# Cross-attention and block-quantised FFN: the rounding offset carried through the transposes, layer norm sums on ScalarE, new orders

**Profile.** How to read it: one execution, slowest core, us unless ns; L and a number is a source line. 1 busy time by engine, 2 the same in 40 slices (tenths; PEclk the granted TensorE clock), 3 DMA queues, 4 the chain that set the end, 5 groups by cost and what they waited for, 6 DMA issues and landing times.

```text
span 159.6 us, 2383 instructions; the slowest of 8 cores (152.7 to 159.6 us)
## 1 busy us (share of the span) xinstructions
PE 134.0 (84%) x859; PEld 78.2 (49%) x859; DVE 115.6 (72%) x156; ACT 85.8 (54%) x156; POOL 24.4 (15%) x44
## 2 busy tenths in 40 slices
PE   0998999999999979249969998989956999498791
PEld 0345999996655944143424555535422643233340
DVE  6460448998789999088959999994089979999000
ACT  3504426148489879507889799278229753213111
POOL 8000031067020962000710300000000000000000
PEclk9999999999999999857999999999997899879999
DMA  6889999999961899700022500002400900788921
GB/s 140 255 258 364 244 338 304 325 306 259 310 220 14 187 276 331 126 4 0 0 66 66 131 0 4 0 0 57 79 0 10 253 0 2 183 211 125 256 85 66
DMA packets 27971, 23.36 MB, mean 146 GB/s; under 512 B 21355, under 2 KB 21739, under 8 KB 27192
## 3 DMA queue, kind: packets, MB, share of 16 engines
q1 hardware_dynamic: 27960, 23.21, 55.5%
HBM read 16.38 MB, written 2.10 MB: 116 GB/s over the span
## 4 chain that ended last, share of the span: by engine, by line
SPq 22%; DMA 22%; DVE 19%; PE 17%; issue 12%; ACT 4%; POOL 2%; DVEq 0%
DMA xin<-in_x 13%; SPq L282 8%; SPq L295 8%; PE proj_ps L899 7%; DVE q_top L1094 5%; DVE q_val L1123 5%; DMA hqT<-q_val 4%; DMA wpT<-q_val 4%; PE fc_ps L883 3%; PE attn_ps L899 3%; DVE q_val L1149 2%; DVE bn L1207 2%; DVE bn L1159 2%; PE turn_ps L766 1%; POOL var L425 1%
## 5 line engine op out<-in xcount | busy, mean ns | idle before, releaser
L883 PE MATMUL fc_ps<-wfcT,xqT 128*128 128x512 bf16 x128 | 32.5, 391 | 4.8 <-ACT fc_ps L576 4.6
L883 PEld LDWEIGHTS fc_ps<-wfcT,xqT 128*128 128x128 bf16 x128 | 12.3, 99 | 20.2 <-issue 5.0
L589 ACT ACTIVATE hid<-fc_ps 128x1024 f32<-128x1024 f32 x16 | 16.2, 1015 | 9.5 <-DVE q_val L1123 6.1
L766 PE MATMUL turn_ps<-identb,q_val 128*128 128x128 bf16 x144 | 14.6, 226 | 7.5 <-DVE q_val L1123 5.4
L899 PE MATMUL proj_ps<-wpT,hqT 128*128 128x512 bf16 x64 | 16.9, 408 | 4.6 <-DMA hqT<-q_val 3.8
L1094 DVE TENSOR_REDUCE q_top<-hid 128x64 f32<-128x2048 f32 x8 | 18.1, 2280 | 2.1 <-ACT hid L589 1.9
L1123 DVE SCALAR_TENSOR_TENSOR q_val<-w_in,q_mid 128x1024 bf16<-128x1024 f32 (+1 forms) x14 | 18.9, 1371 | 0.1
L1123 DVE SCALAR_TENSOR_TENSOR q_val<-hid,q_mid 128x1024 bf16<-128x1024 f32 (+1 forms) x12 | 18.7, 1570 | 0.0
L1094 DVE TENSOR_REDUCE q_top<-w_in 128x64 f32<-128x2048 f32 x7 | 15.9, 2276 | 2.9 <-DMA w_in<-in_w_fc 2.9
L766 PEld LDWEIGHTS turn_ps<-identb,q_val 128*128 128x128 bf16 x144 | 10.3, 102 | 13.0 <-DVE q_val L1123 7.3
L899 PE MATMUL attn_ps<-wpT,hqT 128*128 128x512 bf16 x64 | 15.1, 379 | 0.0
(11 more groups left out here) (103 smaller groups left out, 206.7 us busy)
## 6 DMA issues: line engine op xcount, KB each, us to landing
w_in<-in_w_fc SPq DMA_DIRECT2D x16, 256.0 KB, 13.9
w_in<-in_w_proj SPq DMA_DIRECT2D x4, 1024.0 KB, 15.2
out<-x SPq DMA_DIRECT2D x8, 256.0 KB, 2.8
hid<-in_WkT SPq DMA_DIRECT2D x1, 1024.0 KB, 8.5
x<-in_WqN SPq DMA_DIRECT2D x1, 1024.0 KB, 9.8
xin<-in_x SPq DMA_DIRECT2D x2, 512.0 KB, 11.5
x<-in_WvT SPq DMA_DIRECT2D x1, 1024.0 KB, 15.6
hqT<-in_WoT SPq DMA_DIRECT2D x1, 1024.0 KB, 16.9
```

What stands on the lines that cost most here:

```text
L589: nc.scalar.activation(hid[T % HID_RING][:, u * blocks:(u + 1) * blocks, :], fc_ps[u][:, :].rearrange("p (b j) -> p b j", j=BLK), ACT.Gelu ...
L766: nc.tensor.matmul(turn_ps[k % 2][:, j * P:(j + 1) * P], q_val[:, i % Q_RING, col:col + P], identb[:, :], start=(j == 0), stop=False, skip ...
L883: mm = nc.tensor.matmul(bank, xqT[:, T, c, :], wfcT[:, c, cols], start=False, stop=(c == KC - 1), skip_group_check=T in SEEDED)
```

**Timings so far.**

- time, median of 3 (lowest to highest): 162.22 us (162.14 to 162.65)
- profiled execution: its time: 161.58 us
- profiled execution: span of its slowest core: 159.6 us
- spans of the eight cores: 152.7 to 159.6 us
- TensorE busy (matmul): 134.0 us, 84% of the span
- VectorE busy: 115.6 us, 72%
- ScalarE busy: 85.8 us, 54%
- GpSimd busy: 24.4 us, 15%
- read from HBM / written: 16.38 MB / 2.10 MB
- VectorE busy in 20 us stretches from 0: 9.1, 16.1, 18.2, 14.5, 17.9, 13.3, 18.6, 7.9
- TensorE busy in the same stretches: 14.8, 19.7, 18.5, 14.9, 17.6, 17.2, 17.0, 14.2
- granted TensorE clock in the same stretches: 1.00, 1.00, 1.00, 0.83, 1.00, 1.00, 0.88, 0.93

**Computes.**

```python
def block_quant(v, m_bits, bk):          # m_bits = 3, bk = 32, along the last axis
    vb = v.reshape(*lead, K // bk, bk)
    amax = jnp.max(jnp.abs(vb), axis=-1, keepdims=True)
    e = jnp.floor(jnp.log2(jnp.maximum(amax, tiny)))
    scale = jnp.exp2(e - m_bits)
    return (jnp.round(vb / scale) * scale).reshape(v.shape)

def lowprec_linear(x, w, b, m_bits, bk):
    return jnp.einsum('bsk,nk->bsn', block_quant(x, m_bits, bk), block_quant(w, m_bits, bk)) + b

def ffn(x):                              # 512 -> 2048 -> 512
    h = jax.nn.gelu(lowprec_linear(x, w_fc, b_fc, 3, 32), approximate=False)
    return lowprec_linear(h, w_proj, b_proj, 3, 32)

x = x + xattn(layernorm(x), ctx, mask)   # one head, 77 keys
x = x + ffn(layernorm(x))
```

**Change tried.** The hidden activations are no longer freed of their middle before they are turned. All eight are turned by DMA as they are, with the offset in them, and the offset leaves at the end of each tile's second linear by one product of the negated, turned middles (`hid_away`, twice 64 rows) with the sums of w_proj over each block of 32 (`wp_sums`, a bf16 high part and a remainder), which TensorE makes once per half of w_proj. The other jobs that DMA turns (`LESSENED`) still have the middle subtracted on VectorE. Of x, jobs 1 to 3, and of w_proj, job 2, move from TensorE to DMA as well; the jobs that DMA turns are 15 instead of 9. For six of eight tiles ScalarE makes the second layer norm's sum (with the copy out of the attention's bank) and its sum of squares; two tiles keep the statistics on VectorE. The order of the loads, of `STREAM` and of each engine's list is new.

```diff
-DMA_TURNED = (
-    ("wp", 0), ("wp", 1), ("hid", 0), ("wp", 3), ("hid", 3), ("hid", 4), ("hid", 5), ("hid", 6), ("hid", 7),
+DMA_TURNED = (
+    ("wp", 0), ("wp", 1), ("x", 1), ("hid", 0), ("wp", 2), ("x", 2), ("wp", 3), ("hid", 1), ("x", 3), ("hid", 2),
+    ("hid", 3), ("hid", 4), ("hid", 5), ("hid", 6), ("hid", 7),
 )
+LESSENED = [job for job in DMA_TURNED if job[0] != "hid"]
+SUMMED = (0, 2, 3)
...
@@ SyncE: a hidden job is turned as soon as block_sum has written it
-                sp.wait_ge(q_less, less_through(job, half or 0))
+                if job in LESSENED:
+                    sp.wait_ge(q_less, less_through(job, half or 0))
+                else:
+                    sp.wait_ge(q_sum, sums_through(job, half or 0))
...
@@ SyncE: loads
+            sp.dma_start(xin[0][:, 0:2, :], x_g[0][:, 0:2, :]).then_inc(x_ahead, 16)
             sp.dma_start(wq, WqN).then_inc(wq_loaded, 16)
-            sp.dma_start(xin[0][:, 0:2, :], x_g[0][:, 0:2, :]).then_inc(x_ahead, 16)
+            load_weights(1)
             sp.dma_start(xin[0][:, 2:TILES, :], x_g[0][:, 2:TILES, :]).then_inc(x_loaded[0], 16)
-            load_weights(1)
+            sp.dma_start(mask_in[0][:, :], mask_g[0]).then_inc(mask_loaded[0], 16)
+            sp.dma_start(wv, WvT).then_inc(wv_loaded, 16)
             load_weights(2)
-            sp.dma_start(wv, WvT).then_inc(wv_loaded, 16)
-            sp.dma_start(mask_in[0][:, :], mask_g[0]).then_inc(mask_loaded[0], 16)
+            sp.dma_start(wo, WoT).then_inc(wo_loaded, 16)
+            sp.dma_start(xin[1][:, :, :], x_g[1]).then_inc(x_loaded[1], 16)
...
             load_weights(3)
-            sp.dma_start(wo, WoT).then_inc(wo_loaded, 16)
...
             load_weights(4)
-            sp.dma_start(xin[1][:, :, :], x_g[1]).then_inc(x_loaded[1], 16)
...
@@ ScalarE
             def middle_away(job):
+                if kind == "hid":
+                    need(act, proj_done, n - HQT_RING + 1)
+                    act.wait_ge(turned, k + 1)
+                    nc.scalar.activation(hid_away[:, n % HQT_RING, :], turn_ps[k % 2][:, 0:P], ACT.Copy, scale=-1.0)\
+                        .then_inc(turned_out, 1)
+                    return
...
+            def sums_away(p):
...
+                nc.scalar.activation(wp_sums[r, :], turn_ps[k % 2][r, :], ACT.Copy).then_inc(sums_high, 1)
...
+                nc.scalar.activation(sums_raw[r, :], turn_ps[k % 2][r, :], ACT.Copy).then_inc(turned_out, 1)
...
             def attn_out(T):
...
-                nc.scalar.activation(x1[g][:, t, :], av_banks[t % 2][:, :], ACT.Copy).then_inc(av_out, 1)
+                if T // 2 in SUMMED:
+                    o = nc.scalar.activation(x1[g][:, t, :], av_banks[t % 2][:, :], ACT.Copy, accum_out=sum2[:, T:T + 1])
...
+            def squares(T):
...
+                nc.scalar.activation(squared, x1[g][:, t, :], ACT.Square, bias=centre2[:, T:T + 1],
+                                     scale=1.0 / float(np.sqrt(E)), accum_out=sumsq2[:, T:T + 1]).then_inc(squares_done, 1)
...
@@ TensorE
+            def sums_of_wp(p):
...
+                for n in (2 * p, 2 * p + 1):
+                    wait_turned(("wp", n), WIDE // E - 1)
...
+                for i in range(2 * KC):
+                    c = 2 * KC * p + i
+                    rows = members[:, FIRST - KC * c:FIRST - KC * c + P]
+                    mm = nc.tensor.matmul(turn_ps[k % 2][:, :], rows, wpT[:, c, :], start=(i == 0), stop=(i == 2 * KC - 1))
...
             def proj(T, u):
...
                     mm = nc.tensor.matmul(bank[:, :], hqT[:, T % HQT_RING, c, :], wpT[:, c, :],
-                                          start=False, stop=(c == HC - 1), skip_group_check=True)
+                                          start=False, stop=False, skip_group_check=True)
+                if u == HC // KC - 1:
+                    pe.wait_ge(turned_out, unit_done(("hid", T), MIDDLE))
+                    pe.wait_ge(sums_high, 2)
+                    pe.wait_ge(sums_ready, 2)
+                    mm = nc.tensor.matmul(bank[:, :], hid_away[:, T % HQT_RING, :], wp_sums[:, :], start=False, stop=True,
+                                          skip_group_check=True)
...
@@ VectorE's list, from hid 3 on
-            block_pairs(("hid", 3))
-            block_sum(("hid", 3))
-            block_less(("hid", 3))
+            block_sum(("hid", 3), 0)
...
-            block_pairs(("hid", 7))
-            block_sum(("hid", 7), 1)
-            block_less(("hid", 7), 0)
-            block_less(("hid", 7), 1)
+            block_sum(("hid", 7))
```

More of the change, by code:

```diff
@@ L62 @@
 HALVED = (
-    ("wfc", 0), ("wfc", 2), ("wp", 0), ("x", 0), ("wp", 1), ("wp", 2), ("wp", 3), ("hid", 4), ("hid", 5), ("hid", 6),
-    ("hid", 7),
+    ("wfc", 0), ("wfc", 2), ("wfc", 3), ("wp", 1), ("x", 1), ("wp", 2), ("wp", 3), ("hid", 3), ("hid", 4),
+    ("hid", 5), ("hid", 6),
 )
 DMA_TURNED = (
-    ("wp", 0), ("wp", 1), ("hid", 0), ("wp", 3), ("hid", 3), ("hid", 4), ("hid", 5), ("hid", 6), ("hid", 7),
+    ("wp", 0), ("wp", 1), ("x", 1), ("hid", 0), ("wp", 2), ("x", 2), ("wp", 3), ("hid", 1), ("x", 3), ("hid", 2),
+    ("hid", 3), ("hid", 4), ("hid", 5), ("hid", 6), ("hid", 7),
 )
 PE_TURNED = [job for job in STREAM if job not in DMA_TURNED]
-UNITS = {job: 3 if job[0] == "x" else 5 for job in PE_TURNED}
-SEEDED = (2, 4, 5, 7)
+LESSENED = [job for job in DMA_TURNED if job[0] != "hid"]
+SUMMED = (0, 2, 3)
+MEAN_ORDER = (0, 1, 4, 5, 6, 7)
+SQUARE_ORDER = (0, 1, 5, 4, 7, 6)
+STATS_ORDER = (2, 3)
+AGGR_ORDER = (1,)
+MIDDLE = -1
+TURN_ORDER = (
+    ("wfc", 0, MIDDLE), ("wfc", 0, 0), ("wfc", 0, 1), ("wfc", 0, 2), ("wfc", 0, 3), ("wfc", 1, MIDDLE),
+    ("wfc", 1, 0), ("wfc", 1, 1), ("wfc", 1, 2), ("wfc", 1, 3), ("wfc", 2, MIDDLE), ("wfc", 2, 0), ("wfc", 2, 1),
+    ("wfc", 2, 2), ("wfc", 2, 3), ("wfc", 3, MIDDLE), ("wfc", 3, 0), ("wfc", 3, 1), ("wfc", 3, 2), ("wfc", 3, 3),
+    ("x", 0, MIDDLE), ("x", 0, 0), ("x", 0, 1), ("hid", 0, MIDDLE), ("sums", 0, 0), ("hid", 1, MIDDLE),
+    ("sums", 1, 0), ("hid", 2, MIDDLE), ("hid", 3, MIDDLE), ("hid", 4, MIDDLE), ("hid", 5, MIDDLE),
+    ("hid", 6, MIDDLE), ("hid", 7, MIDDLE),
+)
+UNIT = {unit: k for k, unit in enumerate(TURN_ORDER)}
+SEEDED = (3, 4, 6, 7)
 JOBS = (
-    ("k", 0), ("k", 1), ("k", 2), ("k", 3), ("key_bias", 0), ("keys", 0), ("keys", 1), ("keys", 2), ("keys", 3),
-    ("xT", 0), ("key_mean", 0), ("xT", 1), ("xT", 2), ("xT", 3), ("v", 0), ("v", 1), ("v", 2), ("v", 3), ("xT", 4),
-    ("xT", 5), ("xT", 6), ("xT", 7),
[3 rows of a table added]
 )
@@ L93, in sums_through, with unit_done, turned_through @@
     return sum(halves_of(other) for other in STREAM[:i]) + min(half + 1, halves_of(job))
[L96 to L102, removed]
+def unit_done(job, unit):
+    return UNIT[(*job, unit)] + 1
+def turned_through(job):
+    return max(k for (kind, n, _), k in UNIT.items() if (kind, n) == job) + 1
 def less_through(job, half=1):
-    k = DMA_TURNED.index(job)
-    return sum(halves_of(other) for other in DMA_TURNED[:k]) + min(half + 1, halves_of(job))
+    k = LESSENED.index(job)
+    return sum(halves_of(other) for other in LESSENED[:k]) + min(half + 1, halves_of(job))
 def turn_count(job, half=1):
@@ L171, in xattn_ffn @@
         mask_in = [sb(f"mask_in{g}", [P, TILES * S2], I32) for g in range(GROUPS)]
-        mask_add = [sb(f"mask_add{g}", [P, TILES, S2], F32) for g in range(GROUPS)]
+        mask_add = [mask_in[g][:, :].bitcast(F32).rearrange("p (t k) -> p t k", k=S2) for g in range(GROUPS)]
         bn1 = sb("bn1", [P, ALL_TILES, 6], F32)
@@ L234, in xattn_ffn @@
         vals_done, vals_ready = sem("vals_done"), sem("vals_ready")
-        mask_step, mask_ready = sem("mask_step"), sem("mask_ready")
+        mask_step, mask_ready = [sem(f"mask_step{g}") for g in range(GROUPS)], sem("mask_ready")
         ln1_stats, ln1_mv, ln1_var, rstd1_ready = (sem(n) for n in ("ln1_stats", "ln1_mv", "ln1_var", "rstd1_ready"))
@@ L252, in xattn_ffn @@
         away_zeroed, rows_zeroed = sem("away_zeroed"), sem("rows_zeroed")
+        members_step, members_ready, sums_high, sums_cut, sums_ready = (
+            sem(n) for n in ("members_step", "members_ready", "sums_high", "sums_cut", "sums_ready"))
+        mean2_ready, nmean2_step, squares_done = sem("mean2_ready"), sem("nmean2_step"), sem("squares_done")
         seeded, fc_done, staged = sem("seeded"), sem("fc_done"), sem("staged")
@@ L350, in _ @@
             sp.dma_start(bfc[:, :], b_fc.rearrange("(a n) -> a n", a=1).broadcast_to([P, HID])).then_inc(bias_rep_in, 16)
-            turn(("wp", 0), 0)
-            turn(("wp", 0), 1)
+            turn(("wp", 0))
             turn(("wp", 1), 0)
             turn(("wp", 1), 1)
+            turn(("x", 1), 0)
+            turn(("x", 1), 1)
             turn(("hid", 0))
+            turn(("wp", 2), 0)
+            turn(("wp", 2), 1)
+            turn(("x", 2))
             turn(("wp", 3), 0)
             turn(("wp", 3), 1)
-            turn(("hid", 3))
+            turn(("hid", 1))
```

(158 more changed lines are left out.)

386 lines of the change are left out of this document (191 added, 195 removed), and 3 rows, old and new, of the table JOBS.

**Estimate beforehand.** From about 55 us on, VectorE's quantisation and TensorE's products were taken to limit the kernel together, each waiting in turn. 162.2 us less 2.6 us of TensorE work and 4.1 us of its waits gave 155.5 us, range 150.0 to 162.0 us.

**Outcome.** Run time went down by 3.7%.

| | before | after |
|---|---|---|
| time, median of 4 (lowest to highest) | 162.44 us (162.14 to 163.02) | 156.49 us (154.70 to 157.75) |
| ratio to before, 95% interval | | 0.963 (0.958 to 0.968) |
| profiled execution: time / span of its slowest core | 161.58 / 159.6 us | 157.75 (the longest of the four) / 156.0 us |
| spans of the eight cores | 152.7 to 159.6 us | 141.6 to 156.0 us |
| VectorE busy | 115.6 us | 104.9 us |

The change makes the kernel 3.7% faster. The slowest core gained 3.6 us between the two profiles, but the fastest one 11.1 us: the cores now differ by 14.4 us.

A forecast was written before the change was run, and what follows sets the result against it.

The forecast's parts named there:

- VectorE loses 8.6 us of work: On VectorE: 8.0 us of hidden subtractions and 4.1 us of statistics leave, 1.4 and 2.1 us of subtractions come: 8.6 us less.
- TensorE loses 2.6 us: On TensorE: eighteen turning units leave, 8.0 us; sixteen block-sum products and eight corrections come, 5.4 us: 2.6 us less.
- 4.1 of 7.7 us of TensorE's waits go: After 60 us: about 4.1 us of TensorE's two large waits go, as VectorE does less and ring slots free sooner.
- the two waits: TensorE's large waits after 60 us, 5.08 and 2.63 us; the first goes back to VectorE waiting for w_proj's DMA transposes.
- The loads reach the first linear at about the same time: Before the first linear: no shift expected, since its last weights and the first x are quantised in the same stretch.
- The other side: DMA transpose queue: half of six added jobs cost 5.65 us each, 17 us against 8.6 saved: 170.6 us; slower: chance 0.18.

**Why the prediction was right, and where its terms were off.**

The forecast was 155.5 us (150 to 162), faster; measured were 156.49 us, from 162.44 us. The main cause is that the hidden activations are no longer freed of their offset on VectorE: with that subtraction alone put back there, for all eight hidden jobs, the kernel took 166.2 us, 1.009 of the kernel before (0.995 to 1.023), where the change had 0.963 (0.958 to 0.968). On core 4, from the first linear to VectorE's last instruction, VectorE then had 74.2 instead of 63.9 us of work, and the stretch grew by 9.7 us. Two of the eight jobs had not been subtracted there before the change, so the run puts back some 2.9 us more than the change took away. The mechanism of the forecast, that VectorE's work and the waits behind it set the time, holds. That its sum came within 1 us is in part luck: two terms were too small, and a third, put at zero, was a loss that offset them.

- *VectorE loses 8.6 us of work.* This held: by their rows the subtractions and the statistics lost 8.4 us together (11.7 to 7.4 and 5.5 to 1.4 us), at the prices expected, 0.689 and 1.224 us for the two sizes of the subtraction. Over the whole span VectorE lost 10.7 us on the profiled cores (115.6 to 104.9 us); most of the rest is one cast at the start, which took 2.65 us before and 0.23 us after and stands in no term. The Trainium skill, "VectorE: DVE Perf Modes", section "The perf-mode tier table", gives 1,224 ns for a bf16 tensor_tensor of 2,048 elements; the trace agrees.
- *TensorE loses 2.6 us: fewer turns, less the new products.* This term was too small. From the first linear to the end of core 4 its busy time fell from 77.1 to 71.8 us, 5.4 us, at a mean clock of 0.98 before and 1.00 after; over the whole execution of that core it was 3.4 us (129.0 to 125.6 us), since 2 us more lie ahead of the first linear. The sixteen block-sum and eight correction products came at the price expected.
- *4.1 of 7.7 us of TensorE's waits go.* This term was too small as well. In the same stretch TensorE's idle time fell from 17.3 to 9.9 us, 7.4 us. VectorE's own idle time up to its last instruction fell from 11.0 to 2.5 us, and its wait for w_proj's transposes (7.2 us on core 4, up to 6.3 us at once) is gone. VectorE works nearly without a gap, and the work put back on it lengthened the stretch nearly one for one. From the first linear to its end core 4 takes 81.7 us instead of 94.4 us, 12.8 us less, where 6.7 us were forecast. The forecast also left out what went along with these waits: on the slowest core before, TensorE stood at half clock from 67 to 73 us, at the first of the two waits, and from 121.5 to 124.5 us, behind the second; on core 4 after the change the clock was 1.00 from the first linear to the end.
- *The loads reach the first linear at about the same time.* This step failed. On core 4 the first linear starts at 62.8 instead of 58.8 us, after 4.0 us more of waits of VectorE for pieces of w_fc and x; on the three cores that set the time it starts at 70.3 to 74.1 us, 11 to 15 us later than before. On these three TensorE waited 1.2 to 1.9 us for the query weights (WqN) at 19 us, with shorter idle times behind it, and then stood at half clock for 14 to 24 us (mean 0.57 to 0.74 from 20 to 40 us). With the old early order put back the kernel took 153.3 us, 0.942 (0.932 to 0.953), so this order gives back about 3 us. It does not account for all: three cores still fell in that run. Eight idle products ahead of the wait for WqN did not help (157.9 us). What makes a core fall stays open.
- *The other side: six more jobs through the DMA queue, 170.6 us.* It did not come. VectorE waits 1.2 us for a transpose on core 4 and 2.7 us on core 0, although the DMA engines are busy for 0.58 instead of 0.33 of the stretch.

The other parts: with the layer norm statistics put back on VectorE the kernel took 159.0 us (0.969 of the kernel before by the medians), so ScalarE's sums are worth some 1 to 2.5 us, a size that the spread of the times does not settle. With both put back, the orders and the moves from TensorE to DMA alone took 167.9 us, 2.3% slower than the kernel before by the medians. By themselves they do not pay: they fill VectorE's idle time, but the first linear starts later and the tail is longer. What the removed subtraction would be worth with the old orders no run shows.

**What to carry to other kernels.**

A constant per block that an engine at its limit adds and takes away again can stay in the data and leave behind the next linear step, as one product with the block sums of the weights: here 24 products of 0.226 us and eight small turns stand for 12.2 us of subtractions. When the profile shows an engine waiting and working in turn, find whether an order can close its gaps: here VectorE had 2.5 us of gaps left in its long stretch, and 10.3 us of work put back then cost 9.7 us. Read the spread of the cores beside the slowest: a gain of 8.7 us on a core that keeps its clock and of 3.6 us on the slowest points to a second, separate loss, here ahead of the first linear.

**What the runs showed of the hardware.**

- With the same program, TensorE fell to half clock on some cores and not on others, on other cores from run to run. Short waits for different releasers preceded it: 1.85 us for a load on core 0 of the kernel after, 1.72 us for GpSimd with the idle products put in, 1.36 us for VectorE in the run with the early order put back.
- The length of one such wait does not tell which cores fall: in the kernel after, cores 2 and 3 waited 1.34 us for a load and 1.50 us for VectorE between 23 and 28 us and kept 1.00, while with the idle products put in core 1 fell at 30 us with no wait above 0.57 us behind it since 20 us.
- Working ahead of one such wait did not keep the clock: in the run with the idle products the mean clock of cores 0 to 3 from 20 to 40 us was 0.71 to 0.78, that of cores 4 to 7 was 1.00.
- The sum that ScalarE makes beside a copy appears as an instruction of its own: on core 4 of the kernel after the accumulator's read took 0.19 to 0.20 us each time, beside 0.59 us for the copy.
